# First attention: where the probabilities are split and turned, and where key stores and key matmuls stand

## The chip, the core and the metric

The kernel runs on one core of a Trainium2 chip. The metric is the device time of one execution in microseconds. TensorE (PE) does the matmuls, VectorE (DVE), ScalarE (ACT) and GpSimd (POOL) the elementwise work, SyncE (SP) issues most of the DMAs.

## What is computed

Four blocks, each added to the tokens `x` (4 batches of 256 tokens, width 512): a cross attention over a context of 1601 rows, a feed-forward block with quantised weights, a second cross attention with 32 heads, a feed-forward block with low-rank experts. The change lies in the first attention alone, one head of width 512 over the context:

```python
Q = jnp.einsum('btx,dx->btd', text, Wq) + bq
K = jnp.einsum('bpx,dx->bpd', features, Wk) + bk
scale = 1.0 / jnp.sqrt(jnp.asarray(K.shape[-1], K.dtype))
scores = jnp.einsum('btd,bpd->btp', Q, K) * scale
attn = jax.nn.softmax(scores, axis=-1)
attended = jnp.einsum('btp,bpd->btd', attn, features)
```

Arithmetic is near fp32: every fp32 operand is split into an fp16 high and low part, and each product is three fp16 matmuls (`mm3`, lines 61 to 63: high by high, high by low, low by high). The same stage also computes keys and values of the second attention, since those need only the context.

## The kernel before

Function `attention0` runs four batches `b`. A batch has two query tiles `q` of 128 tokens. Its context is 13 tiles of 128 rows (`KT0`, the last has 65), cut in four PSUM banks (`CUT0`: three of 512 columns and one of 65). PE does per batch, in this order: keys of heads 0 and 1 for the second attention (`keys(b, h, cuts)`) mixed with the queries, `scores(b, 0)`, `keys(b, 2)`, then for each cut `scores(b, 1)` followed by the PE transposes `turn(b, 0)` of four probability tiles, `keys(b, 3)`, the attended sum of query tile 0 (`attend`) with `turn(b, 1)` between its cuts, `attend` of query tile 1, and 13 value tiles of 12 matmuls each.

Around it, per query tile: DVE takes row maxima of the scores and makes the bias; ACT does the exponentials from PSUM into `prob`, fp32, 128x1601 in SBUF (`exps`). PE turns `prob` into PSUM, ACT makes the high part of the turned tiles (`probs_hi`, line 747), DVE the low part (`probs_lo`, line 817 with the name probT), and PE reads both from `probT`.

Keys go PE, PSUM, ACT high part (`keys_hi`, line 739), DVE low part (`keys_lo`, line 817 with the name k_stage), and SP stores each head (`key_store`, 801 KB). The staging tile has two slots: head 2 takes the slot of head 0, so `keys_hi(b, 2)` waits until the store of head 0 has landed (`k_stored`). Key results use two PSUM banks in turn (`p_free`): PE may begin a job only when DVE is done with the job two places back.

Each engine follows an order written out by hand. SP's order matters here, because a waiting DMA holds back all that stand behind it. `ffn_weights(b, n)` stands for a load of the next piece of feed-forward weights, which waits until DVE is done with an earlier piece, and in batches 2 and 3 also a transposing DMA of the finished piece. DVE works these pieces off between attention steps (`ffn(b, n)`, two instructions on 128x1024). PE runs batches 0 and 1 as a hardware loop, DVE too, ACT batches 0 to 2; batch 3 is written out on all engines.

Of the kernel before, what the change touches and what calls it, by code (L numbers as in the profile page):

```python
# [6 lines left out]
fp16 = mybir.dt.float16  # L7
# [7 lines left out]
NB = 4  # L15
# [5 lines left out]
NC = 1601  # L21
# [461 lines left out]
def attention0(nc, ps, K, M, ctx4, Wq1, Wo1, Wup, Wdn, k_scr, v_scr, wq_scr, wo_scr):  # L483


    with ExitStack() as c:
# [9 lines left out]
        pT = sb("probT0", [128, 2, KT0, 128], fp16)  # L496
# [16 lines left out]
        t_order = [("ln", q) for q in range(QT)] + [("p", q, g) for q in range(QT) for g in range(NG)]  # L513
# [4 lines left out]
        p_order += [("k", h, j) for h in (2, 3) for j in range(4)] + [("pv", 0), ("pv", 1)]  # L518
# [5 lines left out]
        t_split = [x for x in t_order if x[0] in ("ln", "p")]  # L524
# [12 lines left out]
        q_hi, q_lo = sem("q_hi"), sem("q_lo")  # L537
        s_ready, s_free, bias_ready = sem("s_ready"), sem("s_free"), sem("bias_ready")
# [39 lines left out]
        def _(sp):  # L578
# [27 lines left out]

            def key_store(b, h):
                sp.wait_ge(k_staged, b * KVH + h + 1)
                sp.dma_start(k_scr[b, h], kst[:, h % 2].rearrange("p s n -> p (s n)")).then_inc(k_stored[h % 2], 16)

            def batch(b):
# [6 lines left out]
                if b < NB - 1:  # L618
                    sp.wait_ge(M["nat_lo"], (b + 1) * KT0)
                    for j in range(3):  # L620
                        load_context(sp, M, ctx4, b + 1, j)
                ffn_weights(b, 0)
                ffn_weights(b, 1)
                key_store(b, 0)
                key_store(b, 1)
                ffn_weights(b, 2)
                key_store(b, 2)
                ffn_weights(b, 3)
                ffn_weights(b, 4)
# [85 lines left out]
        def _(act):  # L715
# [26 lines left out]
            def probs_hi(b, q, groups=range(NG)):  # L742
                for g in groups:
                    t = min(4, KT0 - 4 * g)
                    r = rows(4 * g)
                    act.wait_ge(t_ready, t_at(b, "p", q, g))
                    nc.scalar.activation(pT[0:r, 0, 4 * g:4 * g + t, :],
                                         tbank(tj["p", q, g])[0:r, 0:t * 128].rearrange("p (t n) -> p t n", t=t),
                                         ACT.Copy, scale=SP_).then_inc(t_hi, 1)
# [12 lines left out]
            def batch(b, more):  # L762
# [23 lines left out]
                for g in range(NG):  # L786
                    probs_hi(b, 0, (g,))
# [4 lines left out]
                keys_hi(b, 3, (2, 3))  # L792
                for g in range(NG):
                    probs_hi(b, 1, (g,))
# [15 lines left out]
            with act.Fori(0, NB - 1) as b:  # L810
                batch(b, True)
            batch(NB - 1, False)

        @block.vector
        def _(dve):
# [16 lines left out]
            def keys_lo(b, h, some=range(4)):  # L832
# [5 lines left out]
                if j == 3:  # L838
# [4 lines left out]
            def probs_lo(b, q, groups=range(NG)):  # L843
                for g in groups:
                    t = min(4, KT0 - 4 * g)
                    n, r = tj["p", q, g], rows(4 * g)
                    dve.wait_ge(t_hi, t_hi_at(b, "p", q, g))
                    lo(pT[0:r, 1, 4 * g:4 * g + t, :].rearrange("p t n -> p (t n)"), tbank(n)[0:r, 0:t * 128], SP_,
                       pT[0:r, 0, 4 * g:4 * g + t, :].rearrange("p t n -> p (t n)"), t_free[n % 2])
# [72 lines left out]
            def batch(b, more, ffn, sums=False):  # L922
# [29 lines left out]
                keys_lo(b, 1, (3,))  # L952
# [3 lines left out]
                ffn(b, 1)  # L956
                maximum(b, 0, 0)
# [3 lines left out]
                keys_lo(b, 2, (1, 2, 3))  # L961
                ffn(b, 2)
                for g in range(NG):
# [9 lines left out]
                for g in range(NG):  # L973
                    probs_lo(b, 1, (g,))
# [41 lines left out]
            with dve.Fori(0, 2) as b:  # L1016
                batch(b, True, magnitudes)
# [4 lines left out]
        def _(pe):  # L1022
# [37 lines left out]
            def turn(b, q, groups):  # L1060
                for g in groups:
                    if g == 0:

                        pe.wait_ge(s_free, 4 * (b * QT + q + 1) + 4)
                    out = t_take(b, "p", q, g)
                    for kt in range(4 * g, min(4 * g + 4, KT0)):
                        o = (kt - 4 * g) * 128
                        last = nc.tensor.transpose(out[0:rows(kt), o:o + 128], prob[:, kt * 128:kt * 128 + rows(kt)],
                                                   K["id32"][:, :])
                    last.then_inc(t_ready, 1)  # L1070

            def weights_taken(b, q):
                for g in (NG - 1, NG - 2):
                    n = tj["p", q, g]
                    pe.wait_ge(t_free[n % 2], b * (TJ // 2) + n // 2 + 2)

            def attend(b, q, tiles, out):
                for kt in tiles:
                    r = rows(kt)
                    last = mm3(nc, out, [pT[0:r, s, kt, :] for s in range(2)], [nat[0:r, s, kt, :] for s in range(2)],  # L1080
                               kt == 0, kt == KT0 - 1)
                if tiles[-1] == KT0 - 1:
                    last.then_inc(p_ready, 1)
# [1063 lines left out]
```

## Time and profile before

| | us |
|---|---|
| median of 3 runs | 2260.49 |
| lowest and highest | 2255.03, 2263.62 |
| the profiled execution | 2262.27 |
| its span | 2260.2 |

The span runs from the first to the last instruction, and 2.1 us lie around it. In the span PE is busy 97%, DVE 77%, ACT 58%, POOL 22%. The first attention reaches from about 43 to 510 us, the second from about 587 us on. The chain of work that ended last is PE for 68% of the span.

### The profile page before, as it was taken

The page shows a single profiled execution, that of the slowest core. Times are in us where ns is not written, and L with a number is a line of the kernel's source. Part 1 is how long each engine was busy: PE and PEld are TensorE (multiplying, and loading weights), DVE is VectorE, ACT ScalarE, POOL GpSimd, SP SyncE. Part 2 cuts the span into 40 slices and gives each one's busy share as a digit, 9 for nine tenths or more (in the row PEclk, how much of TensorE's full clock was granted, in tenths as well). Part 3 has the DMA queues.
Part 4 walks back from the last instruction along what each step waited for, and adds up shares of the span by engine and source line. Part 5 has one row for each costly group of instructions (what it writes and reads, how often), then busy time and mean ns, then how long its engine had stood idle before and what let it go on. Part 6 is the DMA issues. An engine that isn't in the chain of part 4 may idle for free.

```text
span 2260.2 us, 38195 instructions
## 1 busy us (share of the span) xinstructions
PE 2186.0 (97%) x14830; PEld 1416.9 (63%) x14830; DVE 1737.8 (77%) x2685; ACT 1303.7 (58%) x1963; POOL 498.7 (22%) x865
## 2 busy tenths in 40 slices
PE   6999989998799999999999999999999999999999
PEld 3544444543466676766676767676767666767665
DVE  5555545577788888888888888788888888888986
ACT  3232323226477666666667676666666666666761
POOL 2898988720000000001000000100000010000000
PEclk8999999999999999999999999999999999999999
DMA  9787788846699998999999999999999999999991
GB/s 255 237 225 260 218 261 233 221 112 137 143 163 199 166 198 152 196 216 200 167 178 189 156 193 204 203 173 172 184 162 193 200 214 170 181 173 172 171 172 38
DMA packets 1164956, 421.28 MB, mean 186 GB/s; under 512 B 1116658, under 2 KB 1116658, under 8 KB 1164786
## 3 DMA queue, kind: packets, MB, share of 16 engines
q1 hardware_dynamic: 1151394, 381.21, 85.5%
q0 software_dynamic: 10240, 33.56, 4.4%
q10 hardware_dynamic: 3152, 4.20, 0.5%
q8 instruction: 112, 1.84, 0.3%
q14 instruction: 58, 0.48, 0.1%
HBM read 98.52 MB, written 45.63 MB: 64 GB/s over the span
## 4 chain that ended last, share of the span: by engine, by line
PE 68%; DMA 2%; DVE 2%; ACT 2%; issue 1%; SPq 1%; POOL 0%; ACTq 0%; DVEq 0%
PE ps L61 22%; PE ps L63 22%; PE ps L62 22%; DMA weightsT<-weights 2%; DVE row_max L1686 1%; ACT weights L1584 1%; PE ps L1939 1%; PE ps L1940 1%; ACT weights L1590 1%; SPq L1468 0%; PE ps L1963 0%; DVE row_max L1688 0%; SPq L1471 0%; DVE weightsT L1853 0%; PE ps L2034 0%
## 5 line engine op out<-in xcount | busy, mean ns | idle before, releaser
L1584 ACT ACTIVATE weights<-ps,row_max 128x1024 f32<-128x1024 f32 (+1 forms) x512 | 525.0, 1031 | 401.1 <-DVE row_max L1688 400.9
L1686 DVE TENSOR_REDUCE row_max<-ps 128x1 f32<-128x1024 f32 (+1 forms) x512 | 551.9, 1119 | 176.6 <-PE ps L63 176.4
L1667 DVE SCALAR_TENSOR_TENSOR weights<-weights,row_sum 128x1857 f16<-128x1857 f32 x256 | 550.5, 2150 | 13.9 <-ACT weights L1590 13.7
L1590 ACT ACTIVATE weights<-weights,row_sum 128x1857 f16<-128x1857 f32 x256 | 473.0, 1848 | 99.9 <-DMA weightsT<-weights 64.4
L63 PE MATMUL ps<-weightsT,values 128*128 128x256 f16 x1792 | 488.5, 273 | 0.0
L62 PE MATMUL ps<-weightsT,values 128*128 128x256 f16 x1792 | 488.5, 273 | 0.0
L61 PE MATMUL ps<-weightsT,values 128*128 128x256 f16 x1792 | 488.4, 273 | 0.0
L61 PE MATMUL ps<-big,qT 128*128 128x512 f16 (+2 forms) x1152 | 409.5, 358 | 12.9 <-ACT weights L1584 12.8
L62 PE MATMUL ps<-big,qT 128*128 128x512 f16 (+2 forms) x1152 | 408.5, 357 | 0.0
L63 PE MATMUL ps<-big,qT 128*128 128x512 f16 (+2 forms) x1152 | 407.8, 356 | 0.0
L1555 POOL COPY weights<-weights 128x63 f16<-128x63 f16 x256 | 60.3, 235 | 1484.9 <-ACT weights L1590 1484.9
L61 PEld LDWEIGHTS ps<-big,qT 128*128 128x128 f16 x1152 | 112.1, 97 | 133.9 <-issue 16.0
L62 PEld LDWEIGHTS ps<-weightsT,values 128*128 128x128 f16 x1792 | 175.2, 98 | 24.0
L61 PEld LDWEIGHTS ps<-weightsT,values 128*128 128x128 f16 x1792 | 175.1, 98 | 24.1
L63 PEld LDWEIGHTS ps<-weightsT,values 128*128 128x128 f16 x1792 | 175.3, 98 | 20.3
L62 PEld LDWEIGHTS ps<-big,qT 128*128 128x128 f16 x1152 | 112.9, 98 | 117.4 <-issue 1.4
L63 PEld LDWEIGHTS ps<-big,qT 128*128 128x128 f16 x1152 | 112.0, 97 | 113.5 <-issue 0.8
L61 PE MATMUL ps<-xT,big 128*128 128x256 f16 x512 | 140.1, 274 | 2.2 <-issue 2.2
L63 PE MATMUL ps<-xT,big 128*128 128x256 f16 x512 | 140.1, 274 | 0.0
L62 PE MATMUL ps<-xT,big 128*128 128x256 f16 x512 | 140.1, 274 | 0.0
L817 DVE SCALAR_TENSOR_TENSOR k_stage<-ps,k_stage 128x512 f16<-128x512 f32 (+1 forms) x64 | 36.1, 574 | 95.5 <-ACT k_stage L739 95.5
L698 POOL TENSOR_SCALAR wp_spl<-wp_raw 128x512 f16<-128x512 f32 x64 | 100.6, 1572 | 17.2 <-DMA wq_scr<-wp_spl 5.0
(271 smaller groups left out, 3408.1 us busy)
## 6 DMA issues: line engine op xcount, KB each, us to landing
values<-v_scr SPq DMA_DIRECT2D x16, 832.0 KB, 5.8
k_scr<-k_stage SPq DMA_DIRECT2D x16, 801.0 KB, 7.9
big<-k_scr SPq DMA_DIRECT2D x16, 801.0 KB, 6.1
ctx_raw<-in_ctx_dram SPq DMA_DIRECT2D x12, 1024.0 KB, 12.8
v_scr<-xT SPq DMA_DIRECT2D x12, 1024.0 KB, 5.1
wp_raw<-in_L_xattn_Wq_dram POOLq DMA_DIRECT2D x32, 256.0 KB, 4.5
fp_raw<-in_L_ffn_w_up_dram SPq DMA_DIRECT2D x16, 512.0 KB, 5.6
wq_scr<-wp_spl POOLq DMA_DIRECT2D x32, 256.0 KB, 5.0
```

The costliest lines, as they stand in the source:

```text
L61: nc.tensor.matmul(out, a[0], b[0], start=start, stop=False)
L62: nc.tensor.matmul(out, a[0], b[1], start=False, stop=False)
L63: return nc.tensor.matmul(out, a[1], b[0], start=False, stop=stop)
L698: nc.gpsimd.tensor_scalar(wspl[:, s, 0, :], wraw[:, s, :], SW, None, ALU.mult).then_inc(w_hi, 1)
L817: nc.vector.scalar_tensor_tensor(dst, src, scale, hi, ALU.mult, ALU.subtract).then_inc(done, 1)
L1555: nc.gpsimd.tensor_copy(hl[:, q, 0, NK:NKA], hl[:, q, 0, NK - LAST:NK - LAST + DUP]).then_inc(hi_packed, 1)
L1584: nc.scalar.activation(sc[:, q, o:o + w], scores_half(f), ACT.Exp, bias=mx[:, q, 2:3], scale=1.0 / (SQ * SX), accum_out=rs[:, q, f:f + 1]) ...
L1590: nc.scalar.activation(hl[:, q, 0, 0:NK], sc[:, q, :], ACT.Copy, scale=rs[:, q, 3:4]).then_inc(h_done, 1)
L1667: nc.vector.scalar_tensor_tensor(dst, src, scale, hi, ALU.mult, ALU.subtract).then_inc(done, 1)
L1686: last = nc.vector.reduce_max(mx[:, q, f:f + 1], scores_half(f), AX.X)
L1939: nc.tensor.matmul(turned, vb[:, e, kt, HD:2 * HD], pT[:, h % 2, kt, :], start=False, stop=False)
L1940: nc.tensor.matmul(turned, vb[:, e, kt, 0:HD], pT[:, h % 2, KT1 + kt, :], start=False, stop=True).then_inc(pv_done, 1)
```

## The change

1. The probabilities are split where they lie. ACT makes the high part of the whole tile in one instruction of 128x1601 from `prob` into `pn`, and DVE the low part in one instruction. `pn` lies in slot 0 of the value staging tile (`vst`), and is used for both query tiles in turn.
2. Two transposing DMAs per query tile (high and low, 13 tiles of 128x128 each, issued by SP in `turn_probs`) turn them. PE's transposes are gone. The turned tile of query 0 is `probT0`, that of query 1 lies in slot 1 of `vst`.
3. New waits: `probs_hi(b, 1)` on ACT waits until both transposing DMAs of query 0 have landed, `probs_hi(b, 0)` until those of the batch before have and the value store of slot 0; `attend(b, q)` waits for its two transposing DMAs; the transposing DMAs of query 1 wait for the value stores of slot 1.
4. SP stores keys of heads 0 and 1 ahead of the feed-forward pieces 0 and 1.
5. Keys: the last cut of head 1 is now computed after the first cut of `scores(b, 0)`, and DVE splits it after `ffn(b, 1)`. Head 3 is computed in the order of cuts 0, 1, 3, 2.
6. Batches are written out on PE, ACT and DVE.

```diff
-        pT = sb("probT0", [128, 2, KT0, 128], fp16)
+        vflat = [M["vst"][:, i].rearrange("p h t s n -> p (h t s n)")[:, 0:2 * KT0 * 128] for i in range(2)]
+        pn = vflat[0].rearrange("p (s k) -> p s k", s=2)
+        pT = [sb("probT0", [128, 2, KT0, 128], fp16), vflat[1].rearrange("p (s t n) -> p s t n", s=2, t=KT0)]
...
-        p_order += [("k", h, j) for h in (2, 3) for j in range(4)] + [("pv", 0), ("pv", 1)]
+        p_order += [("k", 2, j) for j in range(4)] + [("k", 3, j) for j in (0, 1, 3, 2)] + [("pv", 0), ("pv", 1)]
...
+            def turn_probs(b, q):
+                if q == 1:
+                    sp.wait_ge(v_stored[1], V_STORES[1] * (b + 1))
+                for i, ready in enumerate((prob_hi, prob_lo)):
+                    sp.wait_ge(ready, b * QT + q + 1)
+                    sp.dma_start_transpose(pT[q][:, i], pn[:, i]).then_inc(prob_turned[q], 16)
...
+            def probs_hi(b, q):
+                act.wait_ge(s_free, 4 * (b * QT + q + 1) + 4)
+                if q:
+                    act.wait_ge(prob_turned[0], 32 * (b + 1))
+                elif b:
+                    act.wait_ge(prob_turned[1], 32 * b)
+                    act.wait_ge(v_stored[0], V_STORES[0] * (b + 1))
+                nc.scalar.activation(pn[:, 0, 0:NC], prob[:, :], ACT.Copy, scale=SP_).then_inc(prob_hi, 1)
...
                 keys_lo(b, 2, (1, 2, 3))
+                probs_lo(b, 0)
                 ffn(b, 2)
-                for g in range(NG):
-                    if g < NG - 1:
-                        maximum(b, 1, g)
-                    probs_lo(b, 0, (g,))
-                    if g == 1:
+                for g in range(NG - 1):
+                    maximum(b, 1, g)
+                    if g == 0:
                         ffn(b, 3)
                 row_sum(b, 0, chain)
                 bias(b, 1, 3, chain)
-                keys_lo(b, 3, (1, 2, 3))
+                keys_lo(b, 3, (1,))
+                probs_lo(b, 1)
+                keys_lo(b, 3, (3, 2))
                 ffn(b, 4)
-                for g in range(NG):
-                    probs_lo(b, 1, (g,))
...
+                scores(b, 0, (0,))
                 keys(b, 1, (3,))
-
-                pe.wait_ge(q_lo, (b + 1) * DC)
-                scores(b, 0)
+                scores(b, 0, (1, 2, 3))
                 keys(b, 2)
...
+                scores(b, 1)
+                keys(b, 3, (0, 1, 3, 2))
+                for q in range(QT):
+                    attend(b, q)
```

SP's DMAs of batch 0 up to the last key store, before. `ctx_raw` is the next batch's context, `fp_raw` a feed-forward piece, `k_scr` a key store:

```order
11 L293 DMA ctx_raw<-in_ctx_dram 128x4x512 x3
12 L589 DMA fp_raw<-in_L_ffn_w_up_dram 128x2x512 x2
13 L609 DMA k_scr<-k_stage 128x3204 x2
14 L589 DMA fp_raw<-in_L_ffn_w_up_dram 128x2x512
15 L609 DMA k_scr<-k_stage 128x3204
16 L589 DMA fp_raw<-in_L_ffn_w_up_dram 128x2x512 x2
17 L609 DMA k_scr<-k_stage 128x3204
```

The same stretch of SP in the changed kernel, with the transposing DMAs of query tile 0 (`probT<-xT`) and 1 (`xT<-xT`):

```order
11 L293 DMA ctx_raw<-in_ctx_dram 128x4x512 x3
12 L619 DMA k_scr<-k_stage 128x3204 x2
13 L592 DMA fp_raw<-in_L_ffn_w_up_dram 128x2x512 x3
14 L615 DMA_TRANSPOSE probT<-xT 128x13x128 x2
15 L619 DMA k_scr<-k_stage 128x3204
16 L592 DMA fp_raw<-in_L_ffn_w_up_dram 128x2x512
17 L615 DMA_TRANSPOSE xT<-xT 128x13x128 x2
18 L592 DMA fp_raw<-in_L_ffn_w_up_dram 128x2x512
19 L619 DMA k_scr<-k_stage 128x3204
```

The first two key stores now stand ahead of the pieces, and the turning of query tile 0 stands behind the load of the fifth piece.

ACT in batch 3 of the changed kernel, from the high part of query tile 0 (the first L761) to the last key of head 3 (L741 are exponentials, L751 key high parts):

```order
222 L761 ACTIVATE xT<-prob 128x1601 [waits v_stored0,a_prob_turned1,a_s_free]
223 L751 ACTIVATE k_stage<-ps 128x512 [waits a_p_ready,a_k_stored1]
224 L741 ACTIVATE prob,rs<-ps,mx 128x512 [waits a_bias_ready]
225 L741 ACTIVATE prob,rs<-ps,mx 128x512
226 L751 ACTIVATE k_stage<-ps 128x512 [waits a_p_ready]
227 L741 ACTIVATE prob,rs<-ps,mx 128x512
228 L741 ACTIVATE prob,rs<-ps,mx 128x65
229 L761 ACTIVATE xT<-prob 128x1601 [waits a_prob_turned0,a_s_free]
230 L751 ACTIVATE k_stage<-ps 128x65 [waits a_p_ready]
231 L751 ACTIVATE k_stage<-ps 128x512 [waits a_p_ready]
```

Before, the two last keys of head 3 stood ahead of the high parts of the probabilities, and these were four instructions that read PE's transposes; now they stand behind one instruction that waits for DMAs.

DVE in batch 3 of the changed kernel, from the low part of query tile 0 to the last key of head 3:

```order
311 L826 SCALAR_TENSOR_TENSOR xT<-prob,xT 128x1601 [waits a_p_free0,a_prob_hi]
312 L892 TENSOR_SCALAR fp_tern<-fp_raw,tot 128x1024 [waits a_f_turned0,a_f_loaded0]
313 L895 SCALAR_TENSOR_TENSOR fp_tern<-fp_raw,tot,fp_tern 128x1024 [waits a_f_half]
314 L830 TENSOR_REDUCE mx<-ps 128x1 [waits a_s_ready]
...
326 L826 SCALAR_TENSOR_TENSOR k_stage<-ps,k_stage 128x512 [waits a_p_hi]
327 L826 SCALAR_TENSOR_TENSOR xT<-prob,xT 128x1601 [waits a_prob_hi]
328 L826 SCALAR_TENSOR_TENSOR k_stage<-ps,k_stage 128x65 [waits a_p_hi]
329 L826 SCALAR_TENSOR_TENSOR k_stage<-ps,k_stage 128x512 [waits a_p_hi]
```

The low part of a whole query tile now stands ahead of `ffn(b, 2)`, and that of query tile 1 ahead of the last two keys of head 3, whose PSUM banks `attend` takes next.

## Rows read from the trace of the kernel before

**Rows 1.** The page, part 1: busy time, share of the span, instructions of each engine.
```profile
PE 2186.0 (97%) x14830; PEld 1416.9 (63%) x14830; DVE 1737.8 (77%) x2685; ACT 1303.7 (58%) x1963; POOL 498.7 (22%) x865
```

**Rows 2.** Windows: length, busy by engine (PE, PEld, DVE, ACT, POOL), PEclk, DMA share, GB/s.
```profile
312.00:324.00 12.00, 5.79 (x31) 2.33 (x29) 1.88 (x5) 4.05 (x12) 10.27 (x10) 0.72 0.69 277
604.00:609.00 5.00, 4.87 (x46) 3.58 (x47) 4.79 (x8) 3.98 (x5) 0.36 (x2) 1.00 1.18 194
614.00:620.00 6.00, 5.34 (x24) 2.94 (x25) 4.80 (x8) 3.83 (x7) 0.36 (x2) 0.72 1.31 190
1000.00:1200.00 200.00, 198.35 (x1444) 138.85 (x1443) 166.88 (x233) 136.04 (x195) 19.00 (x64) 1.00 1.00 184
```

**Rows 3.** Timeline of PE (start, duration): first score and first value matmul, each batch.
```profile
70.87 0.38 PE L61 MATMUL ps<-big,qT 128*128 128x512 f16 x1
126.30 0.38 PE L61 MATMUL ps<-wv_split,big 128*128 128x512 f16 x1
184.32 0.38 PE L61 MATMUL ps<-big,qT 128*128 128x512 f16 x1
241.22 0.38 PE L61 MATMUL ps<-wv_split,big 128*128 128x512 f16 x1
299.43 0.38 PE L61 MATMUL ps<-big,qT 128*128 128x512 f16 x1
361.87 0.38 PE L61 MATMUL ps<-wv_split,big 128*128 128x512 f16 x1
419.89 0.38 PE L61 MATMUL ps<-big,qT 128*128 128x512 f16 x1
475.91 0.38 PE L61 MATMUL ps<-wv_split,big 128*128 128x512 f16 x1
```

**Rows 4.** Timeline of PE: start of query tile 1's attended sum, and batch 2's long wait.
```profile
232.79 0.39 PE L61 MATMUL ps<-big,probT 128*128 128x512 f16 x1 [0.85 <-DVE probT L817]
319.12 0.61 PE L61 MATMUL ps<-big,wk_split 128*128 128x512 f16 x1 [6.21 <-DVE k_stage L817]
```

**Rows 5.** Timeline of PE: four transposes of probabilities, and the next matmul.
```profile
205.41 0.60 PE L1068 MATMUL ps<-id,prob 128*128 128x128 f32 x4
205.85 0.38 PE L61 MATMUL ps<-big,qT 128*128 128x512 f16 x1
```

**Rows 6.** Waits, 60 to 480 us: total, times, longest.
```profile
ACT k_stage L739 <- DMA k_scr<-k_stage: 41.7, 3, 17.8
```

**Rows 7.** Timeline of ACT, batch 1: high parts of head 3, cuts 0 and 1.
```profile
215.19 0.60 ACT L739 ACTIVATE k_stage<-ps 128x512 f16<-128x512 f32 x1 [2.32 <-PE ps L63]
218.45 0.59 ACT L739 ACTIVATE k_stage<-ps 128x512 f16<-128x512 f32 x1
```

**Rows 8.** Timeline of DVE, batch 1: low part of head 3, cut 1.
```profile
219.08 0.69 DVE L817 SCALAR_TENSOR_TENSOR k_stage<-ps,k_stage 128x512 f16<-128x512 f32 x1 [2.00 <-ACT k_stage L739]
```

**Rows 9.** Timeline of SP's queue, batch 1: the first key store is issued.
```profile
187.65 0.43 SPq L609 DMA_DIRECT2D k_scr<-k_stage  x1
```

**Rows 10.** DMA issues: KB each (none for a transpose), median us from issue to landing.
```profile
k_scr<-k_stage SPq DMA_DIRECT2D x16, 801.0 KB, 7.9
weightsT<-weights SPq DMA_TRANSPOSE x512, 4.8
up_T<-fp_tern SPq DMA_TRANSPOSE x8, 5.1
```

**Rows 11.** One line's instructions, L312, the context's transposing DMAs of 16 tiles.
```profile
DMA to landing us min/median/max: 2.5/6.2/11.4
```

**Rows 12.** Groups by line: out<-in, shapes, count | busy us, mean ns | idle before.
```profile
L1667 DVE SCALAR_TENSOR_TENSOR weights<-weights,row_sum 128x1857 f16<-128x1857 f32 x256 | 550.5, 2150 | 13.9 <-ACT weights L1590 13.7
L1590 ACT ACTIVATE weights<-weights,row_sum 128x1857 f16<-128x1857 f32 x256 | 473.0, 1848 | 99.9 <-DMA weightsT<-weights 64.4
L342 DVE SCALAR_TENSOR_TENSOR big<-ctx_raw,big 128x512 f16<-128x512 f32 x48 | 35.9, 760 | 2.7 <-ACT big L337 2.7
L817 DVE SCALAR_TENSOR_TENSOR k_stage<-ps,k_stage 128x512 f16<-128x512 f32 x48 | 33.2, 692 | 92.5 <-ACT k_stage L739 92.5
```

More of the change, by code:

```diff
@@ L511, in attention0 @@
         NG = -(-KT0 // 4)
-        t_order = [("ln", q) for q in range(QT)] + [("p", q, g) for q in range(QT) for g in range(NG)]
+        t_order = [("ln", q) for q in range(QT)]
         tj = {name: n for n, name in enumerate(t_order)}
@@ L537, in attention0 @@
         q_hi, q_lo = sem("q_hi"), sem("q_lo")
+        prob_hi, prob_lo, prob_turned = sem("prob_hi"), sem("prob_lo"), [sem(f"prob_turned{q}") for q in range(QT)]
         s_ready, s_free, bias_ready = sem("s_ready"), sem("s_free"), sem("bias_ready")
@@ L809, in _ @@
             nc.scalar.activation(K["wv"][:, 0], M["wv_raw"][:, :, :], ACT.Copy, scale=SW).then_inc(wv_hi, 1)
-            with act.Fori(0, NB - 1) as b:
-                batch(b, True)
-            batch(NB - 1, False)
+            for b in range(NB):
+                batch(b, b < NB - 1)
         @block.vector
@@ L837, in keys_lo, with probs_lo @@
                     lo(kst[:, h % 2, 1, o:o + w], pbank(n)[:, 0:w], 1.0 / SW, kst[:, h % 2, 0, o:o + w], p_free[n % 2])
-                if j == 3:
+                if j == (2 if h == 3 else 3):
                     dve.wait_ge(p_free[n % 2], b * (PJ // 2) + n // 2 + 2)
                     dve.sem_inc(k_staged, 1)
[L843 to L849, printed above, removed]
+            def probs_lo(b, q):
+                dve.wait_ge(prob_hi, b * QT + q + 1)
+                lo(pn[:, 1, 0:NC], prob[:, :], SP_, pn[:, 0, 0:NC], prob_lo)
             def magnitudes(b, n):
@@ L1015, in _ @@
                K["wv"][:, 0].rearrange("p c n -> p (c n)"), wv_lo)
-            with dve.Fori(0, 2) as b:
+            dve.wait_ge(wv_lo, 1)
+            nc.vector.memset(pn[:, :, NC:], 0.0)
+            for b in range(2):
                 batch(b, True, magnitudes)
@@ L1058, in keys, with attend @@
                     last.then_inc(p_ready, 1)
[L1060 to L1078, printed above, removed]
+            def attend(b, q):
+                out = p_take(b, "pv", q)
+                pe.wait_ge(prob_turned[q], 32 * (b + 1))
+                for kt in range(KT0):
                     r = rows(kt)
-                    last = mm3(nc, out, [pT[0:r, s, kt, :] for s in range(2)], [nat[0:r, s, kt, :] for s in range(2)],
+                    last = mm3(nc, out, [pT[q][0:r, s, kt, :] for s in range(2)], [nat[0:r, s, kt, :] for s in range(2)],
                                kt == 0, kt == KT0 - 1)
-                if tiles[-1] == KT0 - 1:
-                    last.then_inc(p_ready, 1)
+                last.then_inc(p_ready, 1)
             def query(b, i):
@@ L1124, in batch @@
                 keys(b, 0, (3,))
+                pe.wait_ge(q_lo, (b + 1) * DC)
+                scores(b, 0, (0,))
                 keys(b, 1, (3,))
-                pe.wait_ge(q_lo, (b + 1) * DC)
-                scores(b, 0)
+                scores(b, 0, (1, 2, 3))
                 keys(b, 2)
-                for j in range(4):
-                    scores(b, 1, (j,))
-                    turn(b, 0, (j,))
-                keys(b, 3)
-                out = p_take(b, "pv", 0)
-                weights_taken(b, 0)
-                for g in range(NG):
-                    attend(b, 0, CUT_TILES[g], out)
-                    turn(b, 1, (g,))
-                out = p_take(b, "pv", 1)
-                weights_taken(b, 1)
-                attend(b, 1, range(KT0), out)
+                scores(b, 1)
+                keys(b, 3, (0, 1, 3, 2))
+                for q in range(QT):
+                    attend(b, q)
                 pe.wait_ge(wv_lo, 1)
@@ L1149, in batch @@
                     last.then_inc(p_ready, 1)
-            with pe.Fori(0, 2) as b:
+            for b in range(2):
                 batch(b)
```

26 lines of the change are left out of this document (9 added, 17 removed).

## The prediction, written before the changed kernel was run

> **What bounds the kernel now.** I read the busy shares first: PE is busy 97% of the span, so the time is PE's work plus PE's waits [rows 1]. Then PE's timeline of the first attention, stretch by stretch. The value matmuls at the end of a batch and the keys at its start run without a wait, so what the change can move lies between the first score matmul and the first value matmul of each batch. Those stretches are 126.30 - 70.87 = 55.4, then 56.9, 62.4 and 56.0 us, 230.8 in all [rows 3].
>
> How much of that is work that stays? Query tile 1's attended sum is 39 matmuls of 512 columns in 241.22 - 232.79 = 8.43 us, so 0.216 each [rows 3, 4]. A head's keys or a query tile's scores are 36 of those and 12 of 65 columns (0.03 each, by columns): 8.14. Two scores, two heads and two attended sums are 4 x 8.14 + 2 x 8.43 = 49.4 us per batch, 197.7 in four. The other **33.1 us** are transposes, waits and slow clock.
>
> - Transposes: four take 0.44 us [rows 5], so 26 per batch take 2.9, 11.4 in all.
> - Waits for key stores. ACT waits three times for the store of head 0, 41.7 us in all, 17.8 at worst [rows 6], and PE, two banks later, for ACT and DVE. In batch 2 that costs PE 6.2 us, and the clock falls to its lower level (1.2 GHz) for part of the stretch: 0.72 granted [rows 2, 4]. SP issues the store late: in batch 1 at 187.65, 3.3 us after the scores have begun, because feed-forward pieces that wait for DVE stand ahead of it [rows 3, 9].
> - Waits ahead of the attended sums, like the 0.85 us in [rows 4].
>
> **The change, part by part.**
>
> *Transposes off PE*: minus 11.4, certain, they are on the path.
>
> *Key stores first.* The store of head 0 waits only for DVE's last piece of it, which ends about when the scores start, so it is issued 3 us earlier or more. A store takes 7.9 us to land [rows 10], and ACT wants the slot when the first cut of head 2 is there, 8.5 + 2.6 = 11.1 us after the start of the scores. 7.9 is in time, also with the rest of a context load ahead of it in the queue. What is late next is the chain through the exponentials, which by PE's own pace just fits. So I take all key store waits as gone. The pieces that are moved back are wanted some 15 us later and cost nothing.
>
> *The last cut of head 1 after the first score cut*: it fills a wait for a PSUM bank of under 0.6 us, but then the scores themselves wait for the query's low part. Between 0 and minus 0.3 per batch; I take nothing.
>
> *Written-out batches*: PE, ACT and DVE already run batch 3 that way, in a stretch no longer than batch 1's (56.0 against 56.9) [rows 3]. Nothing, within 1 us either way.
>
> *New waits.* Take t = 0 at the first score matmul. PE's pace: head 2 from 8.5 to 16.7 (with the 0.4 us cut of head 1), scores of tile 1 to 24.8, head 3's cuts 0, 1, 3 end at 27.4, 30.0, 30.4, and cut 2 is next.
>
> 1. Cut 2 needs the bank of cut 1. From ACT's start on cut 0 to the end of DVE's low part of cut 1 it takes 219.08 + 0.69 - 215.19 = 4.6 us now [rows 7, 8], since bias and two exponentials lie between. ACT starts at 27.6, so 32.2. DVE is later than now: behind the low part of tile 0 (t = 19.2 to 21.2) it has two feed-forward pieces of about 2.1 us (two instructions on 1024 columns each, at the 1.16 ns per column of the first row of [rows 12] or a little less), three maxima of about 0.6 and the row sum, to about 28, just where the first cut's high part is ready. I add 0.5: 32.7. PE waits **2.3 us** (1.8 if DVE is on time, 3.5 if the pieces take longer).
> 2. `attend(b, 0)` needs the bank of cut 3. ACT has the high part of cut 1 at t = 32.0, exponentials of 1.2 to 33.2, the high part of tile 1: 1601/1857 x 1.85 = 1.6 to 34.8, DVE's low part 1601/1857 x 2.15 = 1.9, then the 65 columns, to 37.1 [rows 12]. PE ends cut 2 at 32.7 + 2.6 = 35.3: **1.7 us** more. The keys now queue behind a probability split on both engines.
> 3. That high part also waits until both transposing DMAs of tile 0 have landed, wanted at 33.2. SP may issue them only when `ffn(b, 2)` is done, t = 23.4, and behind a load of 512 KB, at 24.0 and 25.3. The nearest row: 15 tiles land 4.8 us after issue in a loaded queue, 8 tiles 5.1 [rows 10]. In 200 us the queues carry 64 of the former at a DMA share of 1.00, so at most 3.1 us each, 2.7 for 13 tiles [rows 2]. First landing 24.0 + 4.2 + 1.5 for the load = 29.7, second 32.4: in time by 0.8. In batches 2 and 3 a transpose of weights and its own load stand ahead as well, about 1.8 us: 34.2, late by **1.0**. A DMA that is late by one microsecond costs PE one.
> 4. `attend(b, 1)`: its low part is ready at 36.8, lands by about 43 to 44, and PE wants it at 37.1 + 8.4 = 45.5. Covered, with 2 us to spare.
> 5. Clock. After PE gaps of 2.8 us in the second attention the granted clock was once 1.00 and once 0.72 [rows 2]; twelve matmuls then took about 1.2 us more. The two new gaps of 2.3 and 1.7 to 2.7 us are of that size. None to 1.7 us per batch; I take 0.5, and 2.0 in all.
>
> New cost: 4 x (2.3 + 1.7) + 2 x 1.0 + 2.0 = 20.0. Sum: 33.1 - 20.0 = **13.1 us less**. After the first attention every stage follows the last one, so the gain should reach the end. The profiled execution took 2262.3 and would take 2249.2; against the median of 2260.5 that is **2247.4**.
>
> Two remarks from the Trainium skill, which the sum does without. The low part now reads two SBUF operands where the turned one read PSUM, while POOL is at work. By the rows such an instruction takes 760 ns against 692 from PSUM, mean over 512 columns [rows 12]; scaled by 1601 columns that is at most 0.2 us in steps 2 and 3. The Trainium skill ("GPSIMD Engine Reference", section 1, Specifications) says that GpSimd shares its SBUF interfaces with VectorE and contends with DVE instructions that have two SBUF inputs; by that rule the sum would be 2 us smaller at most, and the trace agrees. And transposing DMAs moved 184 GB/s with the DMA share at 1.00 [rows 2], while the Trainium skill ("DMA: Bandwidth & Descriptors", section "Latency and other measured facts") gives 350 to 400 GB/s for contiguous ones; by it, as an estimate, a turned half of 426 KB takes 1.2 us, and the gain would be 2 us more. The measured rate decides.
>
> **The rivals.**
>
> *The turned probabilities are late (slower than before).* The context's transposing DMAs, of 16 tiles, landed after up to 11.4 us [rows 11]. If the second one of tile 0 takes that long, it lands at 25.3 + 11.4 = 36.7, 3.5 late in batches 0 and 1, and about 5 in batches 2 and 3. ACT stands there with two key cuts behind it, and PE with the attended sum. That is 15 us more than the forecast, and idle stretches of 5 us bring the lower clock every time, 5 more: 2267. It decides from 13.1/4 = 3.3 us of lateness per batch. For it: POOL's own loads and SP's 801 KB key stores share the queues. Against it: nothing large stands between. Chance 0.12, of it 0.05 for over 2271.8.
>
> *Key stores go out earlier but land when they did*, because 3 MB of context loads stand ahead in the same queue. Then only batch 2 keeps its gain. The other stretches keep about 1 to 2 us each, 4.5 in all: 2252. Chance 0.18.
>
> *The clock falls in every batch*: 4 x 1.7 instead of 2.0, so 5 us more: 2252. For it: two gaps close together. Against: in cut 2 the slower matmuls run while PE would wait anyway. Chance 0.15.
>
> *DMAs and DVE are faster than I think*: no lateness, first wait 1.8, no clock loss: 20.0 - 2 - 2 - 2 = 14 us of new cost, 2241. Chance 0.12.
>
> *The change doesn't reach the end*: the last batch's DVE tail is too long and gives its part back; since batch 3 gains under 2 us in this sum, that costs 2 us at most and lies in the range.
>
> **How the numbers follow.** Forecast 2247.4, chance 0.43, own range 2244 to 2251 (DVE lateness 0 to 1 us per batch, clock 0 to 4). The range from 2240 to 2260 takes in the fast rival, the two of 2252 and a quarter of the late one. A measurement of this kernel can tell 0.5%, 11.3 us, from no change: that bound is 2249.2. Faster by more: most of the forecast (0.32), the fast rival (0.12) and a little of the others (0.05), 0.49. Slower by more: 0.05. Within: 0.46.
>
> **What would show it.** Right: no transposes of `prob` on PE; ACT's wait for key stores gone from head 2; the third cut of head 3 waits about 2.3 us for k_stage and the first attended sum about 1.7 (0 and 1) or 2.7 (2 and 3); stretches from first score to first value near 53.9, 53.9, 54.9 and 54.9. Wrong: ACT's second 128x1601 released by a DMA in all batches (late rival); head 2's high part still released by k_scr (store rival); a granted clock under 0.9 in the stretch of head 3 in each batch (clock rival); a wait at the second attended sum.

## The result and the profile after

The changed kernel takes **2253.6 us** (median of 20 runs, 2247.9 to 2267.0) against 2261.2 for the kernel before (20 runs beside it). The ratio is **0.9975, 95% interval 0.9963 to 0.9986**: 5.7 us less, between 3.2 and 8.4. The two medians lie 7.6 us apart, which is inside that interval. The forecast was 13.1 less. The profiled execution took 2252.5, with a span of 2250.5 (before: 2262.3 and 2260.2).

Part 1 of the page of the changed kernel, which answers to [rows 1]:

```profile
PE 2178.1 (97%) x14722; PEld 1408.5 (63%) x14726; DVE 1739.0 (77%) x2662; ACT 1299.4 (58%) x1939; POOL 513.2 (23%) x865
```

PE has 7.9 us less work, of the 11.4 that the transposes made up; part of the difference is slow clock, as we shall see. Its idle time fell by only 1.8 us. The timeline of PE in the changed kernel, first score and first value matmul of each batch, which answers to [rows 3]:

```profile
69.32 0.39 PE L61 MATMUL ps<-big,qT 128*128 128x512 f16 x1 [0.29 <-DVE qT L916]
...
126.68 0.38 PE L61 MATMUL ps<-wv_split,big 128*128 128x512 f16 x1
...
184.21 0.39 PE L61 MATMUL ps<-big,qT 128*128 128x512 f16 x1 [0.30 <-DVE qT L916]
...
238.17 0.38 PE L61 MATMUL ps<-wv_split,big 128*128 128x512 f16 x1
...
295.80 0.39 PE L61 MATMUL ps<-big,qT 128*128 128x512 f16 x1 [0.40 <-DVE qT L916]
...
351.46 0.38 PE L61 MATMUL ps<-wv_split,big 128*128 128x512 f16 x1
...
408.98 0.39 PE L61 MATMUL ps<-big,qT 128*128 128x512 f16 x1 [0.29 <-DVE qT L916]
...
467.90 0.38 PE L61 MATMUL ps<-wv_split,big 128*128 128x512 f16 x1
```

The stretches are 57.4, 54.0, 55.7 and 58.9 us, 225.9 in all, against 230.8 before and 217.7 forecast. One correction belongs here, which the forecast forgot: the last cut of head 1 now lies inside the stretch, and its 12 matmuls of 65 columns take 0.36 us, 1.4 in four batches. Like with like, the first attention gained 4.9 + 1.4 = **6.3 us**, close to the 5.7 of the ratio. The other 3.4 of the 9.7 us between the two spans lie outside: 1.2 ahead of the first score, 0.5 between batches and 1.7 behind the first attention, which the change doesn't touch.

What stands between? PE's timeline of the changed kernel, the waits of one batch and then the first attended sums of the other three:

```profile
101.66 0.39 PE L61 MATMUL ps<-big,wk_split 128*128 128x512 f16 x1 [1.85 <-DVE k_stage L826]
108.15 0.39 PE L61 MATMUL ps<-big,probT 128*128 128x512 f16 x1 [3.73 <-DVE k_stage L826]
...
221.32 0.39 PE L61 MATMUL ps<-big,probT 128*128 128x512 f16 x1 [2.01 <-DVE k_stage L826]
...
332.92 0.39 PE L61 MATMUL ps<-big,probT 128*128 128x512 f16 x1 [2.01 <-DVE k_stage L826]
...
448.90 0.61 PE L61 MATMUL ps<-big,probT 128*128 128x512 f16 x1 [4.82 <-DVE k_stage L826]
```

The first is cut 2 of head 3 and comes in every batch. A matmul is listed with 0.38 us but the next follows after 0.216, so a listed wait of 1.85 costs the stretch 2.0. Both places name DVE's low part of a key, that is a PSUM bank. But DVE waits for ACT, and ACT for something else. ACT's timeline, changed kernel, high part of query tile 1 in the four batches:

```profile
104.55 1.54 ACT L761 ACTIVATE xT<-prob 128x1601 f16<-128x1601 f32 x1 [2.71 <-DMA probT<-xT]
...
217.72 1.54 ACT L761 ACTIVATE xT<-prob 128x1601 f16<-128x1601 f32 x1 [0.99 <-DMA probT<-xT]
...
329.32 1.54 ACT L761 ACTIVATE xT<-prob 128x1601 f16<-128x1601 f32 x1 [0.99 <-DMA probT<-xT]
...
444.38 1.54 ACT L761 ACTIVATE xT<-prob 128x1601 f16<-128x1601 f32 x1 [2.88 <-DMA probT<-xT]
```

Query tile 0, turned, lands at t = 35.2, 33.5, 33.5 and 35.4, each time after ACT wants to go on. DVE's timeline, changed kernel, low part of query tile 1 in batches 0 and 3:

```profile
106.12 1.83 DVE L826 SCALAR_TENSOR_TENSOR xT<-prob,xT 128x1601 f16<-128x1601 f32 x1 [4.53 <-ACT xT L761]
...
445.96 2.75 DVE L826 SCALAR_TENSOR_TENSOR xT<-prob,xT 128x1601 f16<-128x1601 f32 x1 [4.69 <-ACT xT L761]
```

Seven of the eight took 1.83 us, near the 1.9 of the forecast, one 0.9 more. Then the windows view of the changed kernel, columns as in [rows 2], over the first attended sum of the four batches:

```profile
105.00:119.00 14.00, 10.85 (x43) 4.64 (x44) 5.33 (x6) 1.69 (x3) 12.10 (x10) 0.88 0.96 244
219.00:233.00 14.00, 11.99 (x57) 5.31 (x56) 7.45 (x9) 0.94 (x3) 12.84 (x12) 1.00 1.02 305
331.00:345.00 14.00, 12.08 (x49) 5.16 (x50) 7.18 (x8) 0.55 (x1) 12.85 (x12) 0.88 1.07 296
446.00:460.00 14.00, 11.10 (x42) 4.65 (x43) 6.02 (x6) 0.52 (x2) 11.17 (x10) 0.76 1.15 269
```

In batches 0, 2 and 3 part of the sum ran at the lower level of 1.2 GHz: the granted clock was 0.88, 0.88 and 0.76 of full. From the start of the first matmul to the end of the last the four sums take 10.28, 8.59, 10.28 and 10.75 us: 8.59 is full clock (1.00 in batch 1), so the clock took 1.7, 0, 1.7 and 2.2, 5.5 in all. Together:

| us in four batches | forecast | measured |
|---|---|---|
| wait at cut 2 of head 3 | 9.2 | 8.0 |
| keys queued behind the split of tile 1 | 6.8 | 4.7 |
| turned tile 0 late (ACT's waits) | 2.0 | 7.6 |
| one low part of 2.75 us | 0 | 0.9 |
| slow clock in the first attended sum | 2.0 | 5.5 |
| new cost | 20.0 | 26.7 |
| 33.1 less new cost | 13.1 | 6.4 |

The second line is what is left of the 13.2 us of waits ahead of the first attended sums after the third and the fourth. The last line is the 6.3 us from above, but for rounding.

### The profile page after: what moved, and what is told of

It reads as the page before. It is cut to its first block, busy times and chain, and to the rows that moved or that the text cites. A ratio compares the mean times of both kernels' runs of the same rounds, so it can differ in the third digit from the quotient of the medians.

```text
span 2250.5 us, 37516 instructions
## 1 busy us (share of the span) xinstructions
PE 2178.1 (97%) x14722; PEld 1408.5 (63%) x14726; DVE 1739.0 (77%) x2662; ACT 1299.4 (58%) x1939; POOL 513.2 (23%) x865
## 4 chain that ended last, share of the span: by engine, by line
PE 68%; DVE 2%; ACT 1%; DMA 1%; SPq 1%; issue 1%; POOL 0%; ACTq 0%; DVEq 0%
PE ps L61 22%; PE ps L62 22%; PE ps L63 22%; DMA weightsT<-weights 1%; DVE row_max L1669 1%; ACT weights L1567 1%; SPq L1451 1%; PE ps L1923 1%; PE ps L1922 1%; ACT weights L1573 0%; SPq L1454 0%; SPq L156 0%; PE ps L1946 0%; DVE row_max L1671 0%; DVE weightsT L1836 0%
## 5 line engine op out<-in xcount | busy, mean ns | idle before, releaser
L1650 DVE SCALAR_TENSOR_TENSOR weights<-weights,row_sum 128x1857 f16<-128x1857 f32 x256 | 550.8, 2151 | 11.3 <-ACT weights L1573 11.1
L61 PE MATMUL ps<-big,qT 128*128 128x512 f16 (+2 forms) x1152 | 409.7, 358 | 13.4 <-ACT weights L1567 12.0
L810 ACT ACTIVATE xT<-ps 128x512 f16<-128x512 f32 (+1 forms) x52 | 31.0, 597 | 168.2 <-PE ps L63 168.2
```

The lines of the kernel that those rows point to most:

```text
L61: nc.tensor.matmul(out, a[0], b[0], start=start, stop=False)
L810: nc.scalar.activation(vst[0:rows(kt), kt // 4 % 2, :, kt % 4, 1, :], pbank(pj["v", kt])[0:rows(kt), :].rearrange("p (h n) -> p h n", h=KV ...
L1650: nc.vector.scalar_tensor_tensor(dst, src, scale, hi, ALU.mult, ALU.subtract).then_inc(done, 1)
```

## Experiments

The twelve runs below came in three groups of four, each beside the kernel before on another chip. Medians of different groups compare only roughly, and so the ratios to the kernel before are given as well where it matters.

**Is it SP's place, or the keys behind the split?** Three kernels. The first issues the turning of tile 0 ahead of the load it stood behind:

```diff
-                ffn_weights(b, 2)
                 turn_probs(b, 0)
+                ffn_weights(b, 2)
```

> The changed kernel with one edit on SP: the transposing DMAs of query tile 0 stand ahead of the feed-forward piece that waits for ffn(b, 2), so the high part can go while DVE makes the low part. Theory A (the turned tile is late because of where SP issues it): ACT's second 128x1601 no longer waits for a DMA in any batch; the wait ahead of the first attended sum, 3.7, 2.0, 2.0 and 4.8 us by batch now, falls to about 1.4 in each, 7 us less in all, and with shorter gaps some of the slow-clock loss goes too: 7 to 12 us under the changed kernel. Theory B (the transposing DMAs are slow by themselves, through the issue time of 2.9 us each and the shared queues): landing moves by under 2 us, and the kernel is 0 to 2 us faster.

Measured: 2245.5 us (5 runs), ratio 0.9937 [0.9903, 0.9971]. ACT's high part no longer waits for the turned tile. PE's timeline of this kernel, first attended sum of batch 0:

```profile
105.46 0.39 PE L61 MATMUL ps<-big,probT 128*128 128x512 f16 x1 [1.05 <-DVE k_stage L826]
```

The waits there are 1.05, 1.05, 1.10 and 1.15 us, and all four sums take 8.59: full clock. What remains is the chain through the split, 5.0 us with the 0.16 per wait, which agrees with the 4.7 of the table.

The second leaves SP alone and takes the 65-column cut 3 ahead of the split, on ACT and likewise on DVE:

```diff
-                probs_hi(b, 1)
-                keys_hi(b, 3, (3, 2))
+                keys_hi(b, 3, (3,))
+                probs_hi(b, 1)
+                keys_hi(b, 3, (2,))
```

> The changed kernel with the last cut (65 columns) of head 3 put ahead of the split of query tile 1 on ACT and DVE, nothing on SP. Theory A (the attended sum waits for its PSUM bank, which hangs behind the split): the first attended sum then waits only for its own transposing DMAs, which land at about 35.2, 33.5, 33.5 and 35.4 us after the first score, against 34.8 when PE is ready; waits of about 0.4, 0, 0 and 0.6 in place of 3.7, 2.0, 2.0, 4.8. Query tile 1's turn is then wanted earlier by as much and may cost up to 2 us per batch back. 5 to 14 us under the changed kernel. Theory B (the bank is not what it waits for, the DMAs are): waits in batches 0 and 3 stay above 3 us, gain under 4 us.

Measured: 2248.0 us (8 runs), 0.9933 [0.9913, 0.9953]. The wait ahead of the first attended sum is gone. But the lateness has moved to the second sum in three batches, by 0.95, 1.83 and 7.79 us; the last two sums then ran 10.3 and 10.6 us long. PE's timeline of this kernel in batch 3:

```profile
458.05 0.59 PE L61 MATMUL ps<-big,xT 128*128 128x512 f16 x1 [7.79 <-DMA xT<-xT]
```

and SP's queue ahead of it (issues, with the time each took):

```profile
437.77 2.50 SPq L601 DMA_TRANSPOSE ctx_raw<-fp_tern  x1
440.31 0.86 SPq L592 DMA_DIRECT2D fp_raw<-in_L_ffn_w_down_dram  x1
443.24 6.33 SPq L615 DMA_TRANSPOSE xT<-xT  x2
```

The profiled execution was this kernel's longest, so 7.79 may be more than the usual wait. It shows what remains exposed: the turned tile 1 is wanted 8.4 us after the first sum starts, and its halves cannot be issued before tile 1 is split. In this batch ACT began that split 2.5 us late, since it waited for turned tile 0, and the slowest landing of a half in this kernel took 12.8 us from its issue.

The third has both edits.

> Both edits (transposing DMAs of tile 0 early on SP, last cut of head 3 ahead of the split). Theory A: no wait ahead of the first attended sum, ACT's second split starts about 33 us after the first score and its turn lands about when the second attended sum wants it (43.2); waits of 11 us and most of the slow-clock loss of 5.8 us go: 12 to 18 us under the changed kernel, about 2238. Theory B: a wait appears ahead of the second attended sum in place of the one removed, and the gain is under 6 us.

Measured: 2242.8 us (5 runs), 0.9922 [0.9892, 0.9952]; stretches 51.8, 53.8, 51.8, 52.2. Only the wait at cut 2 stands in every batch. The longer batch 1 has 1.6 us of waits for a PSUM bank in head 2.

**Is it the load ahead, or the wait for `ffn(b, 2)`?** This kernel lets SP wait for the same piece of DVE's work, but issues the turned tile before the load:

```diff
-                ffn_weights(b, 2)
+                sp.wait_ge(f_used, b * NFP + 3)
                 turn_probs(b, 0)
+                ffn_weights(b, 2)
```

> The changed kernel with SP still waiting for ffn(b, 2) before it issues the transposing DMAs of query tile 0, but with the piece's own DMAs (a load of 512 KB, in batches 2 and 3 also a transpose of weights) behind them and not ahead. If the queue ahead is what makes them late: they land 1.5 to 2 us sooner in batches 0 and 1, 2 to 3 us sooner in 2 and 3, and the kernel gains most of what the early turn gained, 5 us or more under the changed kernel. If the wait for ffn(b, 2) is what counts, they are issued only 0.4 us (batches 0, 1) or 2 us (2, 3) sooner, and the gain is under 3 us.

Measured: 2247.5 us (10 runs), 0.9957 [0.9937, 0.9976]; waits ahead of the first sums 1.49, 1.48, 1.05, 1.14, all sums at full clock. ACT's high part of tile 1 waits for no DMA in any batch, so the whole lateness of turned tile 0 came from the load of 512 KB ahead of it, with the transpose of weights that goes with it in batches 2 and 3, and none from the wait for `ffn(b, 2)`. SP's queue of this kernel, batch 0, shows where the time went:

```profile
91.87 3.40 SPq L615 DMA_TRANSPOSE probT<-xT  x2
```

In the four batches the pair keeps the queue for 3.4, 5.0, 3.4 and 4.5 us. In the six profiles where the load stands right ahead of it, both of the changed kernel included, it took 5.6 to 6.7 us in all 24 cases. The 0.4 us by which 1.49 and 1.48 exceed 1.05 are something else: DVE's low part of tile 1 took 2.27 us there instead of 1.83. In the medians this kernel is 6 us faster than the changed one, in the ratios 4, and the two intervals overlap.

**Is the slow clock brought on by the wait?** Ten matmuls whose results nothing uses stand ahead of the first attended sum in each batch, 2.2 us of work where PE would wait:

```diff
+                if q == 0:
+                    for _ in range(10):
+                        nc.tensor.matmul(tbank(0), K["wk"][:, 0, 0, 0:128], K["wk"][:, 0, 1, :], start=True, stop=True)
                 out = p_take(b, "pv", q)
```

> The changed kernel with ten matmuls of 512 columns (2.2 us) on an unused PSUM bank between head 3 and the first attended sum of each batch; their results are not used. They lie inside a wait of 2.0 to 4.8 us, so they cost nothing or 0.2 us. Clock theory: PE is then never idle for more than 2 us there, the first attended sum takes 8.6 us in each batch instead of 10.3, 8.6, 10.3 and 10.8, and the kernel is about 4 to 6 us faster. Rival (the sum is slow for another reason, such as its operands being written or the DMA traffic): it stays at 10.3 or more, and the time does not move.

Measured: 2250.1 us (10 runs), 0.9952 [0.9932, 0.9972]. PE's timeline of this kernel, batches 0 and 3:

```profile
107.39 0.39 PE L61 MATMUL ps<-big,probT 128*128 128x512 f16 x1 [1.11 <-DVE k_stage L826]
...
446.08 0.39 PE L61 MATMUL ps<-big,probT 128*128 128x512 f16 x1 [1.50 <-DVE k_stage L826]
```

The tiles are as late as before (the sums start at t = 38.4, 37.1, 38.6 and 38.8), yet all four take 8.58 to 8.60 us. So the 5.5 us were clock, and not late operands or traffic. This run alone doesn't prove that the wait brings it on. With the fillers counted in, these four waits would be about 3.3, 2.0, 2.8 and 3.7 us long, and over the eleven profiles with this change 5 of the 12 sums behind a wait of 1.8 to 4 us were slow; four fast ones in a row have a chance of about 0.1 (an estimate). The stronger evidence is the count over these profiles: none of the 73 sums behind a shorter wait, or none, was slow, and all three behind 4.8 us and more were. The kernel with work that nobody uses was 3.5 us faster in the medians, but the intervals overlap, so that isn't shown.

**Which part of the change is worth what?** Three kernels. The kernel before with all batches written out:

> The kernel before with its batches written out on PE, DVE and ACT and nothing else. Expected within 1 us of the kernel before; the rival is that loops cost 0.5 us or more per turn through their branches and register instructions, 2 us or more in all.

Measured: 2263.8 us (10 runs), 1.0020 [1.0008, 1.0032].

The same with the key stores of heads 0 and 1 ahead of the feed-forward pieces, and nothing else of the change:

```diff
+                key_store(b, 0)
+                key_store(b, 1)
                 ffn_weights(b, 0)
                 ffn_weights(b, 1)
-                key_store(b, 0)
-                key_store(b, 1)
```

> The kernel before with its batches written out and SP's first two key stores ahead of the feed-forward pieces 0 and 1, nothing else. If the stores' place alone removes the waits of head 2: PE's waits inside head 2's keys (0.5, 1.9, 6.2 and 1.2 us by batch, and 1.5 us of slow clock in batch 2) go, and the kernel is 8 to 12 us faster than before, more than the whole change gave. If the context loads ahead in the queue hold them: only batch 2 gains, 5 us or less.

Measured: 2251.2 us (7 runs), 0.9960 [0.9940, 0.9980]. And the changed kernel with the stores back behind the pieces (the same lines, the other way round):

> The changed kernel with SP's first two key stores back behind the feed-forward pieces 0 and 1. The waits in head 2's keys come back: 0.5 to 2 us in batches 0, 1 and 3, and more than 6 us in batch 2, since the store of head 1 now also waits for ffn(b, 1); 8 to 13 us slower than the changed kernel. If the stores' place did nothing there: no change.

Measured: 2266.6 us (10 runs), **1.0025 [1.0009, 1.0042]**: without the moved stores the change makes the kernel slower. The waits view over 60 to 480 us (total, times, longest) answers to [rows 6]; first the kernel that is only written out:

```profile
ACT k_stage L739 <- DMA k_scr<-k_stage: 56.1, 4, 18.7
```

with the stores moved:

```profile
ACT k_stage L739 <- DMA k_scr<-k_stage: 10.9, 1, 10.9
```

and the changed kernel with the stores back:

```profile
ACT k_stage L751 <- DMA k_scr<-k_stage: 47.1, 4, 16.1
```

In the last, PE's timeline shows what that costs, in batches 1 and 2:

```profile
200.12 0.61 PE L61 MATMUL ps<-big,wk_split 128*128 128x512 f16 x1 [4.60 <-DVE k_stage L826]
...
322.07 0.61 PE L61 MATMUL ps<-big,wk_split 128*128 128x512 f16 x1 [7.10 <-DVE k_stage L826]
```

So the place of two stores is worth 12.6 us in the old kernel (2263.8 to 2251.2) and 13.0 in the new (2266.6 to 2253.6), or 13.6 and 11.3 by the ratios: all of the gain and more. The rest of the change costs 2.4 us with the stores moved (2251.2 to 2253.6) and 2.8 without, 3.4 and 1.1 by the ratios; the intervals overlap in both pairs, so it is no gain that can be measured, and perhaps a small loss. The traces speak for a loss. PE's timeline of the old kernel with the stores moved, first score and first value matmul of batch 2:

```profile
296.17 0.38 PE L61 MATMUL ps<-big,qT 128*128 128x512 f16 x1
...
350.70 0.38 PE L61 MATMUL ps<-wv_split,big 128*128 128x512 f16 x1
```

Its stretches are 54.5, 54.7, 54.5 and 54.5 us, 218.3 in all, against the 225.9 - 1.4 = 224.5 of the changed kernel. The rest of the change took away 11.4 us of transposes and the old waits ahead of the attended sums. PE's timeline of the kernel before shows these, batch 0:

```profile
107.02 0.38 PE L61 MATMUL ps<-big,probT 128*128 128x512 f16 x1 [1.24 <-DVE k_stage L817]
...
117.87 0.39 PE L61 MATMUL ps<-big,probT 128*128 128x512 f16 x1 [0.85 <-DVE probT L817]
```

Over four batches they are 9.3 us with the 0.16 each. Transposes and old waits make 20.7, the new cost is 26.7, and the difference of 6.0 is the 6.2 us between the stretches.

**Does writing out cost time?** The 1.0020 was not expected. Four kernels on one chip: the changed kernel with PE and DVE in hardware loops again for batches 0 and 1 (ACT written out), the kernel with both edits in the same form, and each of the two as it was.

```diff
-            for b in range(2):
+            with pe.Fori(0, 2) as b:
                 batch(b)
```

> The changed kernel with the first two batches of PE and DVE back in hardware loops (ACT stays written out). Theory A: writing out costs time of its own, since the kernel before with all three written out took 1.0020 of its time. Then this kernel takes 2 to 3 us less than the changed kernel, about 2251, ratio to the kernel before 0.9960 +- 0.001, with the same waits at cut 2 (1.85 us) and ahead of the attended sums in all batches. Theory B: writing out costs nothing by itself, and the 1.0020 came from where the waits of batch 2 fell or from ACT's part: then it takes 2253.5, ratio 0.9975 as the changed kernel, within 1.5 us of it.

> The turned tile issued ahead of the third feed-forward piece's load and cut 3 ahead of the split of tile 1, and PE and DVE in hardware loops for the first two batches. Theory A (writing out costs 2 to 3 us): 2240, ratio 0.991, 2 to 3 us under the same kernel written out. Theory B (it costs nothing): 2243, the same as the written-out one of this call. In both no wait ahead of the first attended sum and 1.85 us at cut 2.

> The same edits as in the run with both (turned tile issued earlier, cut 3 ahead of the split), written out, again: if that result stands, ratio 0.992 +- 0.002 (2242 to 2244), and 9 to 12 us under the changed kernel of this call. If it was the chip of that call, the distance to the changed kernel shrinks below 6 us.

> The changed kernel itself beside the three others on one chip. 2253.5 and ratio 0.9975 +- 0.001 if the first comparison stands; first attended sum waits of 2 to 5 us in each batch with ACT's second 128x1601 waiting 1 to 3 us for the turned tile.

| kernel | us (runs) | ratio |
|---|---|---|
| changed, loops | 2254.3 (12) | 0.998 [0.9962, 0.9998] |
| changed | 2254.5 (12) | 0.9978 [0.9966, 0.9991] |
| both edits, loops | 2244.6 (7) | 0.9949 [0.9930, 0.9969] |
| both edits | **2241.2** (6) | **0.9922 [0.9909, 0.9936]** |

Theory A, that writing out costs time of its own, is not borne out: hardware loops on PE and DVE give nothing back in the changed kernel, and with both edits the looped kernel is, if anything, the longer one. Where the 3 us of the written-out old kernel come from stays open. Its profile has the key-store wait of batch 2 at 7.1 us instead of 6.2, which may be chance; ACT's loop was not tried by itself.

The changed kernel came out as it had the first time. Both edits together make it 13.4 us faster (12.7 by the ratios). Against the old kernel with the stores moved that is 0.9922 to 0.9960, 8.6 us, with intervals that don't overlap: once the turning is placed well, taking the transposes off PE does pay. The view of the turning line L615 in that kernel:

```profile
L615 SPq DMA_TRANSPOSE probT<-xT x8: 1469/1962/3349, 88.7 to 423.8; - x8
...
DMA to landing us min/median/max: 3.8/5.4/6.4
```

No wait of ACT for the turned tile is left, and the stretches are 51.8, 52.0, 51.8 and 51.8, 18.5 us less than in the first profile of the changed kernel. By the medians 13.4 of them arrive at the end. PE's timeline shows where the rest went, the keys of batch 2 and the value matmuls of batch 3:

```profile
282.22 0.39 PE L61 MATMUL ps<-big,wk_split 128*128 128x512 f16 x1 [2.38 <-DMA big<-big]
...
461.78 0.39 PE L61 MATMUL ps<-wv_split,big 128*128 128x512 f16 x1 [1.51 <-DVE xT L827]
...
465.19 0.39 PE L61 MATMUL ps<-wv_split,big 128*128 128x512 f16 x1 [0.64 <-DVE xT L827]
```

With 0.89 and 0.56 us at two other places that is 6.0 us of waits for the next context's turned tiles and for DVE's value splits. A faster batch catches up with them. The changed kernel isn't free of the former either: in its second profile, batch 3 waits 3.8 us for the context.

## Why the prediction was wrong in size

**The base of 33.1 us and its parts held.** Transposes are 11.4 and the old waits 9.3, which leaves 12.4 for key stores; the runs measured 12.6 and 13.0 for the stores alone (13.6 and 11.3 by the ratios).

**Key stores first: right.** In the profile of the changed kernel PE waits for none in head 2's keys. ACT still waits once, for 8.2 us, in the same view as above, but PE isn't held:

```profile
ACT k_stage L751 <- DMA k_scr<-k_stage: 8.2, 1, 8.2
```

The rival in which the stores land when they did gave 2252, near the result, and was not the cause.

**Last cut of head 1: nothing, right** in effect: it fills a wait of 0.4 to 0.6 us, and 0.3 to 0.4 remain ahead of the first score. It only moved 0.36 us into the stretch.

**Written out: nothing, within 1 us.** Right for PE and DVE in the changed kernel, but the old one took 3 us more when written out on all three engines.

**Step 1, cut 2: 2.3 us, measured 2.0** in every batch, so DVE was there in time.

**Step 2, the keys behind the split: 1.7 us, measured 1.2.** The place and the mechanism were right; taking the cut ahead of the split removed the wait.

**Step 3, the turned tile: the step that failed.** It said 0 in batches 0 and 1 and 1.0 in 2 and 3. It was 2.7, 1.0, 1.0 and 2.9, 7.6 in all instead of 2.0. The start of the chain was right: DVE ended `ffn(b, 2)` at t = 23.3. SP's queue of the changed kernel, batch 0, from there:

```profile
92.64 0.37 SPq L592 DMA_DIRECT2D fp_raw<-in_L_ffn_w_up_dram  x1
93.06 5.79 SPq L615 DMA_TRANSPOSE probT<-xT  x2
```

Two transposing DMAs kept SP's queue for 5.8 us, 2.9 each, where the forecast put their issues 1.3 apart. The second went out at about t = 26.6 instead of 25.3, and landed 8.6 us later instead of 7.1. The load ahead was charged with 1.5 us of landing, but it also made the two issues longer: without it in front the pair took 3.4 us. The view of the line in the changed kernel (ns per issue; us to landing):

```profile
L615 SPq DMA_TRANSPOSE probT<-xT x8: 1419/2872/4527, 93.1 to 435.3; - x8
...
DMA to landing us min/median/max: 4.2/6.5/9.8
```

The forecast took its landing from a median of other transposing DMAs, when the margin was 0.8 us and the profile itself had a maximum of 11.4 [rows 11]. ACT waits for the last of two DMAs, so a value nearer the upper end was the one to take. The rival "turned late" named this mechanism, and its price was too high: it put the tile 3.5 and 5 us late, where ACT waited 1.0 to 2.9.

**Step 4, the second attended sum: covered, right** in the changed kernel, where the first sum starts late. Once the first sum starts in time, the cover is thin: 7.8 us of wait in one batch of the kernel with the cut first.

**Step 5, clock: 2.0 forecast, 5.5 measured,** the second term that was too small. It hangs on step 3: when the tile was in time, all sums ran at full clock. The clock rival (four times 1.7) had nearly this size. But lateness and clock came together, since the one brings on the other, and the forecast gave that case a chance only at a lateness of 3.3 us per batch and more.

On the two remarks from the Trainium skill. The low part with two SBUF operands took 1.83 us seven times, below the 1.9 that the sum used, and 2.75 once. That once was no chance. POOL's timeline of the changed kernel, batch 3, while DVE was in the low part from 445.96 to 448.71:

```profile
445.87 1.15 POOL L714 TENSOR_TENSOR wp_spl<-wp_raw,wp_spl 128x512 f16<-128x512 f32 x1
```

DVE's instruction ends 1.69 us after POOL's. In the eleven profiles with this split 15 of the 88 low parts began while a TENSOR_TENSOR of POOL was under way, and each ended 1.68 to 1.69 us after it, at 1.88 to 2.75 us; all other low parts took 2.27 or less, 59 of them 1.83. The Trainium skill ("GPSIMD Engine Reference", section 1, Specifications) says that GpSimd's SBUF interfaces are shared with VectorE, with contention when the VectorE instruction has two SBUF inputs. By that rule the low part is held up now and then, and the trace agrees. It is 0.9 us in the table, so the 2 us at most that the remark gave it were not exceeded.

The Trainium skill ("DMA: Bandwidth & Descriptors", section "Latency and other measured facts") gives 350 to 400 GB/s for contiguous transposing DMAs. That made 2 us more gain; no row here gives the transfer alone, but the time went the other way, since an issue of 2.9 us and a landing of 6.5 us (medians) are far above the 1.2 us of transfer estimated from that rate.

## What to carry to other kernels

Work taken off the bounding engine and given to DMAs brings what it took away less the lateness of the last DMA that a queue must pass, and less the clock that each new wait costs: put the issue ahead of loads that nobody needs yet, and the small jobs that free a bank ahead of the long instruction. When a change has several parts, price each by a run of its own: here the moved stores carried 13 us, and the large edit nothing as first ordered, but some 9 us once two small edits had put its pieces in a better order. And where a margin is under a microsecond, take a landing time from the upper end of its spread.

## What was not expected of the hardware

The length of PE's wait doesn't decide alone whether the clock falls. In the changed kernel sums behind a wait of 2.01 us took 8.59 in batch 1 and 10.28 in batch 2. Its second profile has two waits that are alike, in batches 0 and 2, with sums of 10.28 and 8.60:

```profile
107.77 0.39 PE L61 MATMUL ps<-big,probT 128*128 128x512 f16 x1 [3.26 <-DVE k_stage L826]
...
335.55 0.39 PE L61 MATMUL ps<-big,probT 128*128 128x512 f16 x1 [3.27 <-DVE k_stage L826]
```

And in the kernel with loops the shorter wait was the slow one: 10.28 behind 2.48 us, 8.59 behind 3.92:

```profile
107.46 0.39 PE L61 MATMUL ps<-big,probT 128*128 128x512 f16 x1 [2.48 <-DVE k_stage L826]
...
223.24 0.39 PE L61 MATMUL ps<-big,probT 128*128 128x512 f16 x1 [3.92 <-DVE k_stage L826]
```

Every attended sum behind a wait of 1.7 us or less ran at full clock, and none behind 4.8 us or more. Between 1.8 us (a second sum of 10.3 us, in the kernel with the cut first) and 4 us it went either way, 5 slow of 12, at a price of 1.7 us; what else it hangs on wasn't tried.

The issue of one transposing DMA of 13 tiles held SP's queue for 1.4 to 4.5 us, where the feed-forward loads took 0.3 to 1.5, half of them under 0.6. And a pair of them took longer behind a load: 5.6 us and more, against 3.4 to 5.0 with the load put behind.
